# Graph layer on one core: another order of the first stages, and one chunk of strip 0 transposed by TensorE

## The edit

The small vectors (gamma, beta and the two pairs par) are loaded once into row 0 of a zeroed array and spread to all partitions by a TensorE product with ones. The multiplication by 1/std moves behind the product with W: relu of the centred x is multiplied by the diagonal, turned and multiplied by W unscaled, added to the unscaled relu, and GpSimd then scales e by 1/std; h is rectified by ScalarE and scaled by GpSimd separately. Chunk 4 of strip 0 is turned by sixteen TensorE transposes through four PSUM banks, which ScalarE copies out. TensorE applies strip 0 between chunks 1 and 2 of strip 1's projection, and strip 1 between chunks 3 and 4 of strip 2's. The first chunk of adj is loaded ahead of the weights. Declarations of semaphores, some waits and the moves of the old code are left out below.

```diff
+        vectors = sb("vectors", [P, 2 * D + 4])
+        gamma_sb, beta_sb, par_sb = vectors[:, 0:D], vectors[:, D:2 * D], vectors[:, 2 * D:2 * D + 4]
...
+        row0 = cut(first, at_, 2 * D + 4); at_ += 2 * D + 4
+        ones = cut(first, at_, P); at_ += P
...
+        quarters = [acc[:, 0, :], acc[:, 1, :], turn1[:, :], acc[:, LAST, :]]
...
+                load(0, 0, 0)
                 sp.wait_ge(w2_zeroed, 2)
                 for w2, w in ((w2_u, w_u), (w2_i, w_i)):
                     sp.dma_start(w2[0:D, 0:D], w).then_inc(w_landed, 16)
                     sp.dma_start(w2[D:P, D:P], w).then_inc(w_landed, 16)
-                def load(b, c, column):
-                    slot = b * CHUNKS + c
-                    sp.dma_start(a_in[:, slot, :, :], adj_rows[c][:, :, bass.ds(column, W)])\
-                        .then_inc(a_landed[slot], 16)
-                for b in range(2):
-                    for c in range(CHUNKS):
-                        load(b, c, b * W)
-                sp.dma_start(gamma_sb[:, :], gamma.unsqueeze(0).to_broadcast([P, D])).then_inc(affine_landed, 16)
-                sp.dma_start(beta_sb[:, :], beta.unsqueeze(0).to_broadcast([P, D])).then_inc(affine_landed, 16)
+                for c in range(1, CHUNKS):
+                    load(0, c, 0)
+                for c in range(CHUNKS):
+                    load(1, c, W)
...
+                gp.memset(row0, 0.0).then_inc(row0_zeroed, 1)
                 gp.memset(w2_u, 0.0).then_inc(w2_zeroed, 1)
                 gp.memset(w2_i, 0.0).then_inc(w2_zeroed, 1)
                 gp.memset(eps_sb[:, :], EPS).then_inc(eps_made, 1)
-                pool.dma_start(par_sb[:, 0:2], par_u.unsqueeze(0).to_broadcast([P, 2])).then_inc(par_landed, 16)
-                pool.dma_start(par_sb[:, 2:4], par_i.unsqueeze(0).to_broadcast([P, 2])).then_inc(par_landed, 16)
+                gp.memset(ones, 1.0).then_inc(ones_made, 1)
...
+                def by_row(c, t, times):
+                    rows = t[:, c * CHUNK:(c + 1) * CHUNK, :]
+                    per_row = times[:, c * CHUNK:(c + 1) * CHUNK].unsqueeze(2).to_broadcast([P, CHUNK, D])
+                    return gp.tensor_tensor(rows, rows, per_row, ALU.mult)
+                def times_diag(c):
+                    pool.wait_ge(relu_made, c + 1)
+                    by_row(c, hd_sb, diag_sb).then_inc(hd_made, 1)
+                def scale_e(c):
+                    pool.wait_ge(e_summed, c + 1)
+                    by_row(c, e_sb, std0).then_inc(e_made, 1)
                 pool.wait_ge(diag_made, 2)
+                for n in range(CHUNKS + 2):
+                    for lag, step in ((0, times_diag), (2, scale_e)):
+                        if 0 <= n - lag < CHUNKS:
+                            step(n - lag)
                 for c in range(CHUNKS):
-                    lo, hi = c * CHUNK, (c + 1) * CHUNK
-                    pool.wait_ge(h_made, c + 1)
-                    gp.tensor_tensor(hd_sb[:, lo:hi, :], h_sb[:, lo:hi, :],
-                                            diag_sb[:, lo:hi].unsqueeze(2).to_broadcast([P, CHUNK, D]),
-                                            ALU.mult).then_inc(hd_made, 1)
+                    pool.wait_ge(h_relu, c + 1)
+                    by_row(c, h_sb, std0).then_inc(h_made, 1)
                 pool.wait_ge(center_made, 1)
-                pool.wait_ge(hd_made, CHUNKS)
+                pool.wait_ge(h_made, CHUNKS)
                 for c in range(CHUNKS):
                     r = resid[:, c * CHUNK:(c + 1) * CHUNK, :]
                     gp.tensor_tensor(r, r, h_sb[:, c * CHUNK:(c + 1) * CHUNK, :], ALU.add).then_inc(x_plus_h, 1)
                 pool.wait_ge(x_plus_h, CHUNKS)
-                for b in range(2):
-                    move_last(0, b, peeled=True)
+                move_last(0, 1, peeled=True)
...
+                act.wait_ge(row0_zeroed, 1)
+                for lo, v, n in ((2 * D, par_u, 2), (2 * D + 2, par_i, 2), (0, gamma, D), (D, beta, D)):
+                    act.dma_start(row0[0:1, lo:lo + n], v.unsqueeze(0)).then_inc(vectors_landed, 16)
...
+                def relu_x(c):
+                    act.wait_ge(centered0, c + 1)
+                    s.activation(hd_sb[:, c * CHUNK:(c + 1) * CHUNK, :].rearrange("p r d -> p (r d)"),
+                                 h_sb[:, c * CHUNK:(c + 1) * CHUNK, :].rearrange("p r d -> p (r d)"),
+                                 ACT.Relu).then_inc(relu_made, 1)
+                def relu_h(c):
+                    act.wait_ge(e_summed, c + 1)
+                    rows = h_sb[:, c * CHUNK:(c + 1) * CHUNK, :].rearrange("p r d -> p (r d)")
+                    s.activation(rows, rows, ACT.Relu).then_inc(h_relu, 1)
...
-                for n in range(CHUNKS + 3):
-                    for lag, step in ((0, square_x), (1, root_x), (3, copy_hT)):
+                for n in range(CHUNKS + 4):
+                    for lag, step in ((0, relu_x), (0, square_x), (1, root_x), (1, copy_hT), (4, relu_h)):
...
+                def copy_hi(i, b):
+                    act.wait_ge(projected[b][LAST], (i + 1) * TURN)
+                    s.copy(tT_hi[0:D, :], t_ps[D:P, b, 0:W]).then_inc(tT_hi_copied, 1)
+                def spread(st):
+                    act.wait_ge(tT_made, st + 1)
+                    both = tT_sb[:, :, :].rearrange("p w n -> p (w n)")
+                    for a in range(QUADRANTS):
+                        for half in range(2):
+                            s.copy(tT_q[a * Q:(a + 1) * Q, half, :],
+                                   both[half * Q:(half + 1) * Q, a * Q:a * Q + W]).then_inc(tT_spread, 1)
+                def copy_quarter(q):
+                    act.wait_ge(last_moved[0], (q + 1) * TURN // 4)
+                    s.copy(at_last[:, 0, q // 2, q % 2, :], quarters[q]).then_inc(last_turned[0], TURN // 4)
+                def strip(i, b):
+                    move_last(i, b, False)
+                    copy_hi(i, b)
+                    spread(i * 2 + b)
+                copy_hi(0, 0)
+                copy_quarter(0)
+                copy_quarter(1)
+                spread(0)
+                copy_quarter(2)
+                copy_quarter(3)
+                move_last(0, 1, True)
+                copy_hi(0, 1)
+                spread(1)
+                with act.Fori(1, PAIRS) as i:
                     for b in range(2):
-                        st = i * 2 + b
-                        move_last(i, b, peeled)
-                        act.wait_ge(projected[b][LAST], (i + 1) * TURN)
-                        s.copy(tT_hi[0:D, :], t_ps[D:P, b, 0:W]).then_inc(tT_hi_copied, 1)
-                        act.wait_ge(tT_made, st + 1)
-                        both = tT_sb[:, :, :].rearrange("p w n -> p (w n)")
-                        for a in range(QUADRANTS):
-                            for half in range(2):
-                                s.copy(tT_q[a * Q:(a + 1) * Q, half, :],
-                                       both[half * Q:(half + 1) * Q, a * Q:a * Q + W]).then_inc(tT_spread, 1)
-                pair(0, True)
-                with act.Fori(1, PAIRS) as i:
-                    pair(i, False)
+                        strip(i, b)
...
-                def make_h(c):
+                def sum_e(c):
                     dve.wait_ge(std0_made, c + 1)
                     r = std0[:, c * CHUNK:(c + 1) * CHUNK]
                     ordered(v.reciprocal(r, r))
-                    v.scalar_tensor_tensor(out=tiles(h_sb, c), in0=tiles(h_sb, c), scalar=0.0,
-                                           in1=per_tile(std0, c), op0=ALU.max, op1=ALU.mult).then_inc(h_made, 1)
-                def make_e(c):
                     dve.wait_ge(hw_made, c + 1)
-                    v.tensor_tensor(tiles(e_sb, c), acc[:, c, :].rearrange("p (r d) -> p r d", d=D), tiles(h_sb, c),
-                                    ALU.add).then_inc(e_made, 1)
-                for n in range(CHUNKS + 5):
-                    for lag, step in ((0, center_x), (1, var_x), (2, make_h), (5, make_e)):
+                    v.scalar_tensor_tensor(out=tiles(e_sb, c), in0=tiles(h_sb, c), scalar=0.0,
+                                           in1=acc[:, c, :].rearrange("p (r d) -> p r d", d=D),
+                                           op0=ALU.max, op1=ALU.add).then_inc(e_summed, 1)
+                def scale_diag():
+                    dve.wait_ge(diag_landed, 16 * 2)
+                    dve.wait_ge(vectors_spread, 1)
+                    ordered(v.tensor_copy(vectors[:, :], acc[:, LAST, 0:2 * D + 4]))
+                    for j, (lo, hi) in enumerate(((0, USER_TILES), (USER_TILES, TILES))):
+                        ordered(v.tensor_tensor(par2_sb[:, j:j + 1], par_sb[:, 2 * j:2 * j + 1],
+                                                par_sb[:, 2 * j + 1:2 * j + 2], ALU.mult))
+                        v.tensor_scalar(diag_sb[:, lo:hi], diag_sb[:, lo:hi], par2_sb[:, j:j + 1], None, ALU.mult)\
+                            .then_inc(diag_made, 1)
```

(108 more changed lines are left out.)

## The program it belongs to

```python
# x: 5120x64, adj: 5120x5120, W: 64x64, all float32
h = maximum(layernorm(x), 0)
u = par_u[0] * par_u[1] * (diag_u[:, None] * h[:2048] @ W_u) + h[:2048]
i = par_i[0] * par_i[1] * (diag_i[:, None] * h[2048:] @ W_i) + h[2048:]
e = concatenate([u, i])
y = adj @ (adj.T @ e)
out = x + (y - mean(y)) * rsqrt(var(y) + 1e-5) * ln_gamma + ln_beta + h
```

## The kernel as it stood

| | |
|---|---|
| Median of 3 runs | 398.05 us (397.29 to 398.26) |
| The profiled execution | 396.02 us, span 394.2 us |
| TensorE busy | 374.6 us (95%) |
| VectorE busy | 283.7 us (72%) |
| ScalarE busy | 209.5 us (53%) |
| GpSimd busy | 151.0 us (38%) |
| DMA | 107.80 MB, mean 273 GB/s |

### Profiler output for the unedited kernel

The page is one execution under the profiler, slowest core; times in us unless marked ns, Lnnn a source line. Parts: engine busy times, 40 slices in busy tenths (PEclk is TensorE's granted clock), DMA queues, the critical chain, the costliest instruction groups (busy, mean ns, idle before and its releaser), DMA issues.

```text
span 394.2 us, 10664 instructions
## 1 busy us (share of the span) xinstructions
PE 374.6 (95%) x4474; PEld 199.8 (51%) x4474; DVE 283.7 (72%) x276; ACT 209.5 (53%) x410; POOL 151.0 (38%) x156
## 2 busy tenths in 40 slices
PE   6799999999999999999999999999999999999970
PEld 6676354645455463545545464545545364554350
DVE  5929998768776765877687567768776576877067
ACT  3345866655745638292644738283653829273040
POOL 3494633623614614606052341606244150624015
PEclk9899999999999999999999999999999999999996
DMA  6999999999999999899798989889898989000003
GB/s 196 354 349 346 348 350 348 348 349 348 349 348 348 348 344 335 293 309 304 251 328 288 308 297 320 291 274 320 272 319 288 313 297 312 8 0 0 2 2 133
DMA packets 106411, 107.80 MB, mean 273 GB/s; under 512 B 2720, under 2 KB 105120, under 8 KB 106400
## 3 DMA queue, kind: packets, MB, share of 16 engines
q1 hardware_dynamic: 106048, 107.62, 85.1%
q0 software_dynamic: 64, 0.00, 0.2%
q10 hardware_dynamic: 288, 0.02, 0.1%
HBM read 106.32 MB, written 1.31 MB: 273 GB/s over the span
## 4 chain that ended last, share of the span: by engine, by line
PE 85%; DVE 8%; POOL 3%; DMA 1%; issue 1%; SPq 0%; ACT 0%; DVEq 0%; POOLq 0%
PE t_ps L567 40%; PE acc L583 36%; PE acc L595 9%; POOL moved L264 2%; POOL resid L277 1%; DMA resid<-in_x_dram 1%; DVE at L452 1%; DVE a_in L512 1%; DVE at L424 1%; DVE a_in L515 1%; DVE at L412 1%; DVE var L503 1%; DVE at L417 1%; DVE at L411 0%; DVE a_in L521 0%
## 5 line engine op out<-in xcount | busy, mean ns | idle before, releaser
L452 DVE STREAM_TRANSPOSE at<-a_in 128x1024 f32<-128x1024 f32 x160 | 184.4, 1208 | 48.5 <-issue 24.4
L264 POOL TENSOR_TENSOR moved<-a_in,zero_sb 32x512 f32<-32x512 f32 x120 | 123.7, 1031 | 191.8 <-DMA a_in<-in_adj_dram 184.2
L567 PE MATMUL t_ps<-a_in,e_sb 128*64 128x256 f32 x1600 | 177.7, 380 | 0.6 <-DMA a_in<-in_adj_dram 0.6
L567 PEld LDWEIGHTS t_ps<-a_in,e_sb 128*64 128x64 f32 x1600 | 112.9, 137 | 70.6 <-issue 14.6
L583 PE MATMUL acc<-at,t_rep 32*64 32x512 f32 x2560 | 142.4, 590 | 0.0
L339 ACT COPY moved<-a_in 32x512 f32<-32x512 f32 x200 | 123.0, 615 | 15.9 <-DMA a_in<-in_adj_dram 11.0
L583 PEld LDWEIGHTS acc<-at,t_rep 32*64 32x64 f32 x2560 | 54.7, 132 | 86.4 <-issue 86.4
L352 ACT COPY tT_q<-tT_sb 32x256 f32<-32x256 f32 x160 | 64.5, 403 | 23.2 <-DVE tT_sb L465 19.7
L347 ACT COPY tT_hi<-t_ps 64x256 f32<-64x256 f32 x20 | 7.4, 368 | 103.2 <-PE t_ps L567 103.1
L457 DVE STREAM_TRANSPOSE at_last<-moved 128x2048 f32<-128x2048 f32 x20 | 45.2, 2260 | 0.0
L465 DVE TENSOR_TENSOR tT_sb<-t_ps,tT_hi 64x512 f32<-64x512 f32 x20 | 13.6, 678 | 34.5 <-ACT tT_hi L347 34.5
(11 more groups left out here) (47 smaller groups left out, 80.2 us busy)
## 6 DMA issues: line engine op xcount, KB each, us to landing
a_in<-in_adj_dram SPq DMA_DIRECT2D x100, 1024.0 KB, 8.2
resid<-in_x_dram SPq DMA_DIRECT2D x5, 256.0 KB, 5.6
out_dram<-a_in SPq DMA_DIRECT2D x5, 256.0 KB, 2.0
at<-in_L_gnn_W_u_dram SPq DMA_DIRECT2D x2, 16.0 KB, 4.9
at<-in_L_gnn_W_i_dram SPq DMA_DIRECT2D x2, 16.0 KB, 4.3
gamma_sb<-in_L_gnn_ln_gamma_dram SPq DMA_DIRECT2D x1, 32.0 KB, 7.5
beta_sb<-in_L_gnn_ln_beta_dram SPq DMA_DIRECT2D x1, 32.0 KB, 6.5
at<-in_L_gnn_diag_u_dram ACTq DMA_DIRECT2D x1, 8.0 KB, 3.0
```

The source lines that it names most:

```text
L264: gp.tensor_tensor(dst, src, zero, ALU.subtract).then_inc(last_moved[b], 1)
L452: v.transpose(dst, src).then_inc(turned[b][g], TURN // 2)
L567: ins = t.matmul(t_ps[o:o + D, b, 0:W], e_sb[:, c * CHUNK + r, :], a_in[:, slot, r, :], start=(c == 0 and r < 2), stop=(c == CHUNKS - 1 an ...
```

## Measured

The edit cost 0.66% of the run time.

The changed kernel takes 399.75 us (median of 18 runs, 398.56 to 400.74) against 397.44 us (395.48 to 398.49, 18 runs) for the kernel before. The ratio is 1.0066, 95% interval 1.0052 to 1.0081: slower by 0.7%. That is 2.6 us of 397.44; the two medians differ by 2.3 us. The profiled execution after took 400.56 us, span 398.5 us. Of 25 executions of the kernel before, those with a mean granted clock of 0.986 to 0.990 took 395.3 to 396.6 us and those with 0.979 to 0.981 took 397.1 to 398.9 us; its profiled one (0.987, 396.02 us, span 394.2 us) is of the first kind, so the two traces differ by 4.3 us, more than the medians do.

What follows compares the result with a forecast made beforehand. TensorE was taken as the bound, so its time before the first apply counts: +2.6 transposes, +0.4 late start, +0.8 wait for t, -0.6 load wait, 3.2 us slower. Forecast 401.2 us, range 398.9 to 403.6.

Steps and rivals of the forecast that it cites:

- TensorE is the bound, and every later strip costs the same: From the first apply at 42.8 us nothing holds TensorE; only its time before that point decides the change's worth.
- sixteen transposes cost 2.6 us in full on the bounding engine: Between the projections on TensorE: four transposes take 0.66 us, so the sixteen add 2.6 us.
- t would come near 41 us and TensorE idle 0 to 1.6 us: Before apply 0: VectorE's four chunk turns start near 31 us; TensorE is ready near 40 and waits for t.
- the term of 0.8 us: Before apply 0: TensorE's wait for t, entered in the sum as +0.8 us.
- the first stages gain nothing because the vectors' product stands behind the warm-up: VectorE waits after its first chunk for the product behind 54 warm-up transposes: no gain, perhaps 0.7 us lost.
- the first projection begins at 20 us: Start of strip 0's projection: 20 us against 19.84 before, with strip 0 projected by 33.0 to 33.7 us.
- the late start: First stages up to strip 0's projection: a later start, entered in the sum as +0.4 us.
- the lighter VectorE stage might bring the first projection to 16 us and t never be waited for: Strongest way to the other side, first stages and apply 0: 396.2 us; faster by over 0.3% had chance 0.10.
- 0.6 us is saved on the load of strip 1's last chunk: Strip 1's projection: its last load had delayed it about 0.6 us; entered in the sum as -0.6 us.

## Looking back

### Why the prediction was right, and where its steps were off

The prediction said 401.2 us and slower by 3.2 us; measured were 399.75 us and a ratio of 1.0066 (1.0052 to 1.0081), which is 2.6 us.

The main cause of the loss is that the first apply stands where t has not yet arrived, with too little of TensorE's own work done ahead of it. With the new transposes and the new order alone, on the old first stages, the kernel had the ratio 1.0068 (1.0048 to 1.0087), the same as the whole change. These lines of the kernel before give its count: the last sum of e, the last chunk of strip 1 behind its load, and t.

```profile
29.63 0.69 DVE L430 TENSOR_TENSOR e_sb<-acc,at 128x512 f32<-128x512 f32 x1 [2.27 <-PE acc L557]
...
40.74 1.95 PE L567 MATMUL t_ps<-a_in,e_sb 128*64 128x256 f32 x16 [0.63 <-DMA a_in<-in_adj_dram]
...
42.07 0.66 DVE L472 STREAM_TRANSPOSE t_rep<-tT_q 128x512 f32<-128x512 f32 x1
```

From the last sum of e it took 13.16 us in the kernel before until the first apply began (42.79 - 29.63), with all five chunks of strip 1 projected meanwhile. It takes 10.97 us in the changed kernel (42.04 - 31.07), but three of those chunks are left, 5.27 us of TensorE's work. That is 5.27 - 2.19 = 3.1 us behind; the kernel with the old first stages lost 2.7 us by its ratio. In TensorE's time this is 1.9 us of transposes and 1.65 us of wait for t, less a wait of 0.63 us for a load that is gone. With the first apply one chunk later the wait was gone and the ratio 1.0018 (0.9997 to 1.0039), which cannot be told from the kernel before. By the same count it is still 3.51 - 2.19 = 1.3 us behind, which lies inside this interval.

Point by point:

- That TensorE is the bound, and every later strip costs the same: right. It waits for nothing between the first apply and the end of the strips, in either kernel.
- That sixteen transposes cost 2.6 us in full on the bounding engine: the step that failed. They take 1.9 us (34.82 to 36.72 us), and in this order they pass while TensorE would wait for t in any case: VectorE's chain over the four chunk turns takes 10.96 us from the last e sum to the apply, with them or without. Left out together with the apply one chunk later, the kernel had 1.0034 against 1.0018 with them. Left out alone, TensorE idled 3.69 us, its granted clock fell to 0.50 and the kernel took 402.03 us.
- That t would come near 41 us and TensorE idle 0 to 1.6 us: the mechanism was right, the term of 0.8 us undersized. t was complete at 41.98 us and the wait 1.65 us.
- That the first stages gain nothing because the vectors' product stands behind the warm-up: right, and it is the second finding. The product came at 10.76 us, where 10.8 was forecast, and VectorE stood still for 6.31 us. With only that product moved between the 24th and 25th warm-up transpose the kernel took 395.0 us, ratio 0.995 (0.9929 to 0.9972): 4.6 us less than the changed kernel and 2 us less than the one before. Part of these 2 us goes with the clock: the executions of the kernel before with a mean granted clock of 0.986 to 0.990 took 396.21 us in the median, 1.2 us more than 395.0, which was measured at 0.989 to 0.991.
- That the first projection begins at 20 us: it was 21.18, and strip 0 was projected by 34.8 us instead of 33.0 to 33.7. What was left out is TensorE's clock, granted at 0.50 from about 14.5 to 21.3 us after waits of 2.4 and 1.7 us. With those waits filled by idle transposes the projection began at 19.45 us and the kernel took 399.02 us, ratio 1.0036. The kernel before pays part of this too: its clock stood at 0.50 in its profile from about 15 to 18.5 us, after a wait of 2.44 us. That is one reason why the first stages come out even by the ratios (1.0068 with the old ones, 1.0066 with the new), though in the two traces the first projection began 1.3 us later than before, where the forecast had 0.2 and put the late start at 0.4. With the product moved, TensorE's longest wait there was 1.01 us and the clock stayed at 1.00. The Trainium skill, "TensorE: Matmul & The Clock Gate", section "What's actually happening", has the lower level as the default state, which "activity releases"; these traces agree, as the clock fell after waits and was back at 1.00 once TensorE had worked, with weight products of 1.91 us at 0.50 and 1.06 us at 1.00.
- That the lighter VectorE stage might bring the first projection to 16 us and t never be waited for, given as the way to 396.2 us: neither happened in this kernel. With the product moved the projection began at 15.18 us, but t was still waited for, 1.65 us; the kernel took 395.0 us.
- That 0.6 us is saved on the load of strip 1's last chunk: that wait is gone from the trace. No run here shows what it was worth by itself, and it was hardly a loss of the kernel before: t was complete there at 42.73 us, so the first apply could not have begun before that without the wait for the load either.

The sum was thus near in part by luck: 2.6 us for transposes that took 1.9 us, against a wait of 1.65 us for which it had 0.8. Together these are 3.4 us forecast and 3.55 us measured.

Open is how much the scaling of e on GpSimd, 1.04 us between each sum of e and its projection, costs by itself: it was not undone alone. In the trace of the changed kernel the first projection did not wait for it (e was scaled by 20.61 us, TensorE busy with a weight product until 21.2), and the last one did a little: the 32 products of strip 0's last two chunks took 3.99 us, against 3.67 us in the kernel with the old first stages. Not run either are the new order with chunk 4 turned as before and the transposes in the old order, so what each of the two costs by itself is not measured.

### What to carry to other kernels

When a result that the bounding engine needs is made by a chain on another engine, place its use where the chain ends, and fill until then with work that is ready: here one chunk more (1.76 us) took away a 1.65 us wait. Nothing that another engine waits for should stand behind warm-up work: one small product behind 54 idle transposes cost 4.6 us, with the fall of the clock that came of it. Removing instructions from an engine that then waits for another gains nothing, and a longer wait can cost more than the work did: without 1.9 us of transposes the kernel was some 2 us slower, as TensorE's clock fell in its wait.

### What the runs showed of the hardware that was not expected

- In a wait of 3.69 us TensorE's granted clock fell to 0.50 and stayed there from about 39.4 to 46.2 us, and the apply behind the wait took 9.79 us instead of 7.13. Waits of 1.65, 1.90 and 1.97 us in the same place left it at 1.00.
- The 54 warm-up transposes took 8.77 us in the changed kernel's profile, 8.09 us with the later apply and 8.99 us without the transposes and with the later apply, though nothing ahead of them differs. VectorE waits for their end in these kernels, so its next sums start as much sooner or later. With the product moved in between, the trace shows two paces: 24 took 4.26 us, the next 30 3.44 us.
- VectorE's centring of a chunk took 0.69 us alone and 1.04 to 1.27 us when GpSimd's multiplication had begun before it; its sums over one operand stayed at 0.67 to 0.69 us. Each slowed centring of the changed kernel ended 0.54 to 0.55 us after GpSimd's multiplication, whenever it had begun. The Trainium skill, "SBUF — State Buffer", section "SBUF: two separate sides", has a VectorE operation with two SBUF inputs and a GpSimd operation that reads SBUF exclude each other on a shared port pair; the rows agree in kind.
